# Attention: low shares of the probabilities made for two neighbouring chunks in one GpSimd instruction, none on VectorE, with the products with v ten chunks behind

### Which function is being tuned?

```python
q = _rope(q)
k = _rope(k)
scores = jnp.einsum('bhqd,bhkd->bhqk', q, k) * SCALE
scores = jnp.where(tok_mask[None, None], scores, -jnp.inf)
attn = jax.nn.softmax(scores, axis=-1)
ctx = jnp.einsum('bhqk,bhkd->bhqd', attn, v)
```

### Which lines change?

GpSimd takes the low shares of chunks n and n + 1 (n even) in one instruction. For that `prob` and `p_lo` become 8 slots of 1024 columns, and the second chunk of a pair is written right behind the first, at an offset of the first one's width. ScalarE still writes one chunk per instruction; it looks at the counter of finished products once per pair. VectorE makes no low shares any more. `LAG` goes from 8 to 10. GpSimd's instructions go from 46 to 24 per item, with 896, 384 or 1024 columns.

```diff
-    LAG, RP, SB, FB = 8, 16, 2, 4
-    LO_ON_DVE = tuple(FG0 + 2 * GT * h + GT - 1 for h in (0, 2))
+    LAG, RP, SB, FB = 10, 16, 2, 4
...
+    def width(n):
+        return G - P * second[n % NC][3]
+
+    def place_in_pair(n):
+        start = width(n - 1) if n % 2 else 0
+        return n // 2 % (RP // 2), slice(start, start + width(n))
...
-        prob = s.sb("prob", [P, RP, G])
-        p_lo = s.sb("p_lo", [P, RP, G], F16)
+        prob = s.sb("prob", [P, RP // 2, 2 * G])
+        p_lo = s.sb("p_lo", [P, RP // 2, 2 * G], F16)
...
         @block.gpsimd
         def _(pool):
-            for n in range(NC * ITEMS):
-                if n % NC in LO_ON_DVE:
-                    continue
-                r, w = n % RP, G - P * second[n % NC][3]
-                pool.wait_ge(exp_ready, n + 1)
-                nc.gpsimd.tensor_tensor(p_lo[:, r, :w], prob[:, r, :w], high_half(r)[:, :w], ALU.subtract).then_inc(lo_by_pool, 1)
+            for n in range(0, NC * ITEMS, 2):
+                r, w = n // 2 % (RP // 2), width(n) + width(n + 1)
+                pool.wait_ge(exp_ready, n + 2)
+                nc.gpsimd.tensor_tensor(p_lo[:, r, :w], prob[:, r, :w], high_half(r)[:, :w], ALU.subtract).then_inc(lo_ready, 1)
...
-                    if n >= RP:
-                        act.wait_ge(pv_done, n + 1 - RP)
-                    nc.scalar.activation(prob[:, n % RP, :w], ps_second[:, n % SB, :w], ACT.Exp, scale=SCALE).then_inc(exp_ready, 1)
+                    if n >= RP and n % 2 == 0:
+                        act.wait_ge(pv_done, n + 2 - RP)
+                    nc.scalar.activation(prob[:, r, cols], ps_second[:, n % SB, :width(n)], ACT.Exp, scale=SCALE).then_inc(exp_ready, 1)
...
-            def lo_part(n):
-                r = n % RP
-                dve.wait_ge(exp_ready, n + 1)
-                nc.vector.tensor_tensor(p_lo[:, r], prob[:, r], high_half(r), ALU.subtract).then_inc(lo_by_dve, 1)
...
-                if 2 <= n < NC * ITEMS and (n - 2) % NC in LO_ON_DVE:
-                    lo_part(n - 2)
...
-                pe.wait_ge(lo_by_dve if c in LO_ON_DVE else lo_by_pool, lo_count(n))
+                pe.wait_ge(lo_ready, n // 2 + 1)
                 for t in range(t0, GT):
-                    cols = slice((t - t0) * P, (t - t0 + 1) * P)
+                    cols = slice(span.start + (t - t0) * P, span.start + (t - t0 + 1) * P)
```

More of the change, by code:

```diff
@@ L547, in attention_phase @@
         second_done, exp_ready = s.sem("second_done"), s.sem("exp_ready")
-        lo_by_dve, lo_by_pool = s.sem("lo_by_dve"), s.sem("lo_by_pool")
+        lo_ready = s.sem("lo_ready")
         pv_done = s.sem("pv_done")
@@ L666, in _ @@
                     n = NC * i + c
-                    w = G - P * second[c][3]
+                    r, cols = place_in_pair(n)
                     act.wait_ge(second_done, n + 1)
-                    if n >= RP:
-                        act.wait_ge(pv_done, n + 1 - RP)
-                    nc.scalar.activation(prob[:, n % RP, :w], ps_second[:, n % SB, :w], ACT.Exp, scale=SCALE).then_inc(exp_ready, 1)
+                    if n >= RP and n % 2 == 0:
+                        act.wait_ge(pv_done, n + 2 - RP)
+                    nc.scalar.activation(prob[:, r, cols], ps_second[:, n % SB, :width(n)], ACT.Exp, scale=SCALE).then_inc(exp_ready, 1)
                     if c == SHIFT1_AT and i >= 1:
@@ L793, in with_v @@
                 g, h, kt, t0 = second[c]
-                u, m, r = i % 2, 8 * i + HI * g + h, n % RP
+                u, m, (r, span) = i % 2, 8 * i + HI * g + h, place_in_pair(n)
                 if c == 0:
```

### What did one profiled run look like?

One profiled execution on the slowest core, in us unless ns is written; L12 is line 12 of the kernel. 1 busy time (PEld: TensorE's weight loads), 2 busy tenths in 40 slices (PEclk: granted clock), 3 DMA queues, 4 the chain that ended last, 5 costly groups with the idle time before them and its releaser, 6 DMA issues. The chain is left out here.

```text
span 2199.7 us, 41399 instructions
## 1 busy us (share of the span) xinstructions
PE 2052.7 (93%) x14952; PEld 1714.9 (78%) x14952; DVE 1590.2 (72%) x3465; ACT 1140.7 (52%) x2301; POOL 978.7 (44%) x1451
## 2 busy tenths in 40 slices
PE   6999976999999999979996999999999999999997
PEld 5777754776767676658885988898899998898896
DVE  6676746999999999837884666666666666666665
ACT  4434331666666666646665444444444544444443
POOL 3555432999999999978771000000000000000001
PEclk9999995999999999989997999999999999999998
DMA  6555457544454444238876011111111111111101
GB/s 210 183 179 186 149 184 171 132 118 131 118 129 120 124 126 120 79 91 296 310 281 215 2 58 55 57 58 58 49 58 58 38 35 58 54 58 58 52 22 34
DMA packets 145404, 248.26 MB, mean 113 GB/s; under 512 B 18224, under 2 KB 70512, under 8 KB 145072
## 3 DMA queue, kind: packets, MB, share of 16 engines
q1 hardware_dynamic: 135984, 220.45, 34.3%
q10 hardware_dynamic: 9216, 25.17, 2.9%
HBM read 146.31 MB, written 96.63 MB: 110 GB/s over the span
## 5 line engine op out<-in xcount | busy, mean ns | idle before, releaser
L646 POOL TENSOR_TENSOR b_p_lo<-b_prob 128x512 f16<-128x512 f32 (+3 forms) x736 | 594.2, 845 | 52.5 <-ACT b_prob L671 52.5
L671 ACT ACTIVATE b_prob<-b_ps_second 128x512 f32<-128x512 f32 (+3 forms) x768 | 376.6, 491 | 180.9 <-PE b_ps_second L788 154.1
L1522 ACT ACTIVATE k_raw<-e_ps_h,k_b_sb 128x256 f32<-128x256 f32 x512 | 241.0, 471 | 418.7 <-PE e_ps_h L1651 418.6
L1639 PEld LDWEIGHTS e_ps_h<-k_w,f_w 128*128 128x128 f32 x3072 | 398.2, 188 | 28.1 <-issue 4.8
L1639 PE MATMUL e_ps_h<-k_w,f_w 128*128 128x256 f32 x3072 | 404.3, 280 | 4.9 <-PEq L34 4.4
L1672 PE MATMUL e_ps_y<-f_w,e_h_hi 128*128 128x512 f32 x1024 | 363.4, 395 | 0.0
L788 PE MATMUL b_ps_second<-b_qT,b_kT 128*128 128x512 f32 (+3 forms) x768 | 326.4, 425 | 6.6 <-DMA b_qT<-b_stage 6.4
L1572 DVE TENSOR_TENSOR k_raw<-k_raw,k_x_in 128x256 f32<-128x256 f32 x256 | 107.7, 421 | 303.2 <-ACT k_raw L1522 303.2
L95 POOL TENSOR_TENSOR e_coef<-e_mean_var,k_norm_consts 128x1 f32<-128x1 f32 x32 | 8.8, 274 | 704.3 <-DVE e_mean_var L1609 704.3
L1531 ACT ACTIVATE e_h_hi<-k_raw 128x256 fp32r<-128x256 f32 (+1 forms) x512 | 266.6, 521 | 84.4 <-DVE k_raw L1574 84.4
L802 PEld LDWEIGHTS b_ps_ctx<-b_v,b_prob 128*128 128x128 bf16 x2304 | 183.1, 98 | 157.5 <-POOL b_p_lo L646 64.4
(11 more groups left out here) (155 smaller groups left out, 3566.9 us busy)
## 6 DMA issues: line engine op xcount, KB each, us to landing
qk_cols<-a_qk_sb SPq DMA_DIRECT2D x128, 256.0 KB
b_qT<-qk_cols SPq DMA_DIRECT2D x192, 128.0 KB, 3.2
b_kT<-qk_cols SPq DMA_DIRECT2D x192, 128.0 KB, 3.5
xnT_tiles<-c_xnT ACTq DMA_DIRECT2D x32, 512.0 KB, 4.6
k_w<-xnT_tiles SPq DMA_DIRECT2D x16, 1024.0 KB, 5.2
v_rows<-a_v_sb SPq DMA_DIRECT2D x32, 388.0 KB, 6.1
b_v<-v_rows SPq DMA_DIRECT2D x16, 776.0 KB, 4.7
a_x_sb<-x SPq DMA_DIRECT2D x16, 512.0 KB, 5.6
```

The lines of the kernel that those rows point to most:

```text
L646: nc.gpsimd.tensor_tensor(p_lo[:, r, :w], prob[:, r, :w], high_half(r)[:, :w], ALU.subtract).then_inc(lo_by_pool, 1)
L671: nc.scalar.activation(prob[:, n % RP, :w], ps_second[:, n % SB, :w], ACT.Exp, scale=SCALE).then_inc(exp_ready, 1)
L1522: nc.scalar.activation(h[:, f % 2, k], ps_h[:, bank(t, f), 0:G], ACT.Gelu_apprx_tanh, bias=b1_sb[:, f:f + 1]).then_inc((h0_ready, h1_ready ...
L1639: nc.tensor.matmul(ps_h[:, b, 0:G], wts.w1[:, w_, c, cols], xT[:, u, :, x_, c], start=first, stop=False, skip_group_check=True)
```

### How long did it take before?

| | |
|---|---|
| time, median of 3 runs | 2204.95 us (2202.38 to 2205.81) |
| profiled execution, its own time | 2201.51 us |
| its span | 2199.7 us |
| busy in the span | TensorE 93%, weight loads 78%, VectorE 72%, ScalarE 52%, GpSimd 44% |
| low shares on GpSimd | 372.5 us (first start) to 966.3 us (last start) |

### What was expected?

GpSimd was taken to pace the attention stage: minus 50 us for fewer instructions, plus 29 for VectorE's chunks, about 1 us back for later starts and 1 to 2 for running dry, giving 2186 us, range 2177 to 2198.

### Faster or slower?

The kernel now needs 2.6% more time.

The changed kernel takes 2262.03 us (median of 4 runs, 2259.74 to 2264.34), the kernel before 2205.38 us (2202.38 to 2205.98). The ratio is 1.026, with a 95% interval of 1.0244 to 1.0276: slower by 57 us, where 2186 us was predicted.

A forecast was written before the change was run, and what follows sets the result against it.

The forecast's parts named there:

- GpSimd sets the pace before: Attention stage: GpSimd, busy for all of the 100 us between 600 and 700 us, paces the kernel before.
- the sum for GpSimd's own work: Attention stage: GpSimd's work changes by minus 50 us and plus 29 us, net about 21 us less.
- the fixed cost of an instruction: GpSimd: 142 ns per instruction beyond its columns; 352 fewer instructions save 50 us.
- The term for VectorE's chunks: GpSimd takes over VectorE's 32 chunks of 512 columns: plus 29 us.
- the rival named in the prediction: GpSimd: joining saves only 50 ns per instruction, 18 us against 29 added, about 2216 us; slower by over 0.2%: chance 0.05.
- all on the path: Attention stage: it shortens by whatever GpSimd's work shortens, about 21 us net.
- VectorE staying below the new pace: Attention stage: VectorE drops 2.2 us of each item's 37, staying below GpSimd's new pace of about 35.8 us.
- TensorE's roughly 4 us of waiting per item to give: Attention stage: TensorE has roughly 4 us of waiting per item that it can give up.
- The 1 to 2 us set aside for moments in which GpSimd runs dry: Attention stage: TensorE and VectorE, close to the new pace, let GpSimd run dry, costing 1 to 2 us of the gain.

### Why was the prediction wrong?

**The main cause.** Once per item VectorE writes the row maxima for the shift (a cast and a subtraction of 16 columns each), and TensorE, which takes its work in order, stands idle until it has them. In the changed kernel this pause is 1.85 us, in the kernel before 0.42 us. Behind the longer pause TensorE's granted clock falls from 1.00 to 0.50 for some 3 to 4 us, and GpSimd runs out of chunks. In the traces VectorE's instructions with two operands in SBUF, and its casts, end just behind a GpSimd instruction when one is running, and the joined ones last up to 1.9 us. Two things make the pause. First, the division of three or five reductions earlier takes 1.63 to 1.74 us with joined instructions where it took 0.42 us, so the write begins 0.57 us ahead of the moment at which TensorE has nothing else left to do, instead of 1.88 us. With the division turned into a form that waits for nobody this head start was 1.56 us again. Second, the write itself takes 2.08 us: with the lag of ten its subtraction falls behind a GpSimd instruction of 896 columns and takes 1.60 us. (Before, it took 1.95 us in all, so it was long already, but early enough.) In each of these traces the pause is what the write takes, less its head start, plus some 0.35 us, so 1.31 of the 1.43 us by which the pause grew are lost head start.

With the write alone turned into forms that don't wait for GpSimd (and the low share of the maxima left out) the changed kernel took 2215.5 us instead of 2262.0: 46.5 of the 57 us of loss. With only the lag put back to eight, where the write takes 1.36 us, begins 0.65 us ahead and TensorE pauses for 1.05 us, it took 2189.0 us, 0.7% less than the kernel before. With lag eight and only the division moved to its place of lag ten it took 2250.7 us.

**Right: GpSimd sets the pace before.** It was busy without a gap. With the lag at ten but one chunk per GpSimd instruction its work was 17.7 us more than before and the kernel 21 us longer.

**Right in kind, low in size: the sum for GpSimd's own work.** The prediction put the fixed cost of an instruction at 142 ns, took off 50 us for 352 instructions fewer and added 29 us for VectorE's chunks: 21 us less. Measured, the busy time fell from 594.2 to 557.0 us, 37 us less. The fixed cost was right: between the lag of ten with one chunk per instruction (611.9 us) and the changed kernel 384 instructions went and 54.9 us, 143 ns for each. The term for VectorE's chunks was too high: with their fixed cost it comes to 33 us, and 17.7 were measured, as GpSimd's other instructions of 512 columns became shorter (1080 to 1044 ns) once VectorE no longer made low shares beside them. A straight line through the new lengths (830, 1703 and 1902 ns for 384, 896 and 1024 columns) is no steeper than the old one, so the rival named in the prediction, long instructions that run slower per column, didn't come true.

**The step that failed: "all on the path", with VectorE staying below the new pace.** GpSimd's saving was to shorten the stage one for one. VectorE's work was taken as a constant less its 32 low shares, some 34 us of each item against GpSimd's new pace of 35.8. But its instructions' lengths depend on GpSimd's. The division went from 527 to 991 ns, which is 59 us over 128 of them, against 36 us saved by the low shares dropped, and VectorE was busy for 37 us of each item. What its waits did to the order of events, and not its load, then cost the time: an item took 40.7 us. TensorE's roughly 4 us of waiting per item to give were misread as well. It is the wait of the weight loads (64.4 us over 16 items); the matmuls were idle for 3.86 us of 100, some 1.4 us per item, little more than the gain that was forecast.

The sign was in the profile of before: a division between 291 and 1053 ns long, and subtractions and casts of 16 columns that took anything from 0.17 to 0.98 us, while reductions of one form kept nearly one length (650 to 693 ns for 512 columns from PSUM). The instructions whose length varied without their size varying were the ones that waited. The Trainium skill, "SBUF — State Buffer", section "Who interferes with whom", says that a VectorE instruction with two SBUF inputs contends with a GpSimd instruction that reads SBUF, that a cast can do so too, in a two-port mode, in which one side holds a shared pair of ports for its whole instruction, and that on this chip `tensor_reduce` never contends. The traces agree: in the changed kernel all 96 divisions longer than 0.32 us ended 0.1 to 0.2 us behind the end of a GpSimd instruction, and the reduction of 32 columns in SBUF took 185 to 188 ns where the subtraction beside it took 178 to 1603. In one point they show more than the wait for a whole instruction: with the division replaced in the kernel before, a cast waited through seven (5.66 us).

**Also missed: the lag.** Going from eight to ten was given no term. What the lag changed was the order on VectorE. The division ends with a GpSimd instruction, so the two engines leave it in step, and the distance from there to the write of the shift (three reductions with the lag of ten, five with eight) fixes which GpSimd instruction the write meets: one of 896 columns with the lag of ten, one of 384 with eight, in every item of the stage from 400 us on, with lengths equal to 0.02 us. The run that moved only the division (2250.7 us) bears this out; its divisions grew as well, from 926 to 1193 ns. The 1 to 2 us set aside for moments in which GpSimd runs dry were 94 us.

**A first theory that fell as well.** It held that the division's length alone was the loss, by the time that it takes from VectorE. With the division turned into a form that waits for nobody the changed kernel took 2232.8 us, not the 2160 to 2200 expected, and the kernel before became 59 us slower (2260.8 us), as the cast in the write of the shift then waited for up to 6.4 us.

**Still open.** With the shift's write freed the kernel was still 26 us above the one with joined instructions and the lag of eight. Part of it is TensorE's wait for the DMA that brings the shift to its operand: over the kernel it was 18.9 us with the write freed and 18.5 us in the changed kernel, 13.9 us with the lag of ten and one chunk per instruction, but 6.4 us in the kernel before and 8.7 us with joined instructions and the lag of eight. Why it grows with the lag, and what the rest is, no run separated. Nor was it separated how much of an item's extra 5 us (40.7 us in the changed kernel, 36.1 us with the lag put back) is the pause and how much the half clock.

### What carries over to other kernels?

Before making an instruction longer on an engine beside which another one waits, look in the trace at the spread of lengths (least, median, most) of the other engine's small instructions. Here those that varied were waiting, and they waited for the longer instruction. Where one of them stands on a path that an in-order engine waits for, or just ahead of it, look at how much earlier than needed that path is done, and free it first: a reduction over an axis of length one in place of a cast took 180 ns whatever GpSimd did. And change one thing at a time: joining the instructions (with VectorE's low shares moved) was worth 13 to 16 us with the lag of eight, and cost 38.5 us with the lag of ten (2223.5 to 2262.0 us).

### What did the runs show of the hardware that was not expected?

- A two-operand subtraction on VectorE waited for the rest of the running GpSimd instruction (1.60 us at most behind one of 1.67), but a cast could wait through many of them: 5.66 us behind seven GpSimd instructions of 0.4 to 1.03 us each, until GpSimd had nothing to do. The longest took 6.43 us, for 16 columns.
- A division that no longer waited made the kernel before 2.6% slower. Waits repeat within 0.02 us from item to item, so a small shift in order moved every item the same way, and a mean wait said little.
- Pauses of TensorE of about 1.05 us once per item left its granted clock at 1.00, those of 1.85 us were followed by 0.50 for 3 to 4 us. With the write freed, three of thirteen pauses of 1.2 to 1.5 us were.
